# A transformer layer by Strassen-Winograd products: another order of the products in a step, S2 in block c's place, and slots refilled in the order of their release

**Profile.** The page is one execution under the profiler, slowest core; times in us unless marked ns, Lnnn a source line. Parts: engine busy times, 40 slices in busy tenths (PEclk is TensorE's granted clock), DMA queues, the critical chain, the costliest instruction groups (busy, mean ns, idle before and its releaser), DMA issues.

```text
span 4388.0 us, 71415 instructions; the slowest of 8 cores (4364.9 to 4388.0 us)
## 1 busy us (share of the span) xinstructions
PE 3422.2 (78%) x25248; PEld 2445.4 (56%) x25248; DVE 2555.0 (58%) x3004; ACT 1493.0 (34%) x3299; POOL 206.7 (5%) x424
## 2 busy tenths in 40 slices
PE   4688888984887738989874588773889988958977
PEld 2455665773555515666664355561666666846656
DVE  3655556766455666555655554566655557766566
ACT  3233333552333522222333133341333334523334
POOL 0000000000000000000001000000000000000000
PEclk8799999997998968999775799896999999978988
DMA  8355556894567984666885456797555558867788
GB/s 145 88 129 135 137 137 169 204 210 148 139 165 204 228 198 109 145 142 163 206 209 180 151 141 171 198 242 175 131 136 135 132 131 215 221 169 174 184 236 239
DMA packets 273307, 743.00 MB, mean 169 GB/s; under 512 B 22336, under 2 KB 177984, under 8 KB 214848
## 3 DMA queue, kind: packets, MB, share of 16 engines
q0 software_dynamic: 51264, 381.80, 44.1%
q1 hardware_dynamic: 221696, 356.63, 23.8%
HBM read 841.21 MB, written 207.62 MB: 239 GB/s over the span
## 4 chain that ended last, share of the span: by engine, by line
PE 52%; DMA 27%; DVE 10%; issue 5%; ACT 4%; SPq 1%; DVEq 0%; ACTq 0%; another core or an unknown queue 0%; POOL 0%; POOLq 0%
PE bk L771 31%; PE bk L870 19%; DMA raw<-w 7%; DMA xs<-x 4%; DMA raw<-wqkv 2%; DMA raw<-wo 1%; DMA xs<-xin 1%; DMA xs<-qd 1%; ACT fin L1045 1%; DMA xs<-xn_w3C 1%; DVE raw L1113 1%; DMA xn_w3A<-fin 1%; DVE xs L1168 1%; DVE xs L1170 1%; DVE xs L1208 1%
## 5 line engine op out<-in xcount | busy, mean ns | idle before, releaser
L870 PE MATMUL bk<-xs,raw 128*128 128x512 f16 x4352 | 1050.1, 403 | 344.9 <-DMA raw<-w 146.2
L870 PEld LDWEIGHTS bk<-xs,raw 128*128 128x128 f16 x4352 | 442.9, 103 | 912.6 <-issue 481.1
L771 PE MATMUL bk<-xs,wlb 128*128 128x256 f16 x5440 | 698.1, 284 | 88.2 <-ACT e1b L1008 88.1
L771 PE MATMUL bk<-xs,wla 128*128 128x256 f16 x5440 | 684.1, 280 | 104.4 <-ACT e1a L1008 104.4
L771 PE MATMUL bk<-xs,raw 128*128 128x256 f16 x4896 | 625.0, 279 | 59.8 <-DVE wlb L1082 50.6
L771 PEld LDWEIGHTS bk<-xs,wlb 128*128 128x128 f16 x5440 | 549.6, 102 | 191.0 <-issue 105.1
L771 PEld LDWEIGHTS bk<-xs,wla 128*128 128x128 f16 x5440 | 542.6, 100 | 200.5 <-issue 120.3
L771 PE MATMUL bk<-xs,wsum 128*128 128x256 f16 x3264 | 420.6, 281 | 256.4 <-DVE xs L1173 151.3
L771 PEld LDWEIGHTS bk<-xs,raw 128*128 128x128 f16 x4896 | 489.7, 100 | 142.3 <-issue 62.6
L771 PEld LDWEIGHTS bk<-xs,wsum 128*128 128x128 f16 x3264 | 326.5, 100 | 322.5 <-issue 264.3
L1107 DVE TENSOR_TENSOR raw<-raw 128x4096 f16<-128x4096 f16 x68 | 155.8, 2292 | 567.3 <-PE bk L771 531.5
(11 more groups left out here) (118 smaller groups left out, 3409.9 us busy)
## 6 DMA issues: line engine op xcount, KB each, us to landing
raw<-w POOLq DMA_DIRECT2D x192, 1024.0 KB, 12.1
raw<-wqkv POOLq DMA_DIRECT2D x48, 1024.0 KB, 12.5
raw<-wo POOLq DMA_DIRECT2D x32, 1024.0 KB, 13.3
s_w12A<-wsum SPq DMA_DIRECT2D x16, 1024.0 KB, 5.0
raw<-s_w12A POOLq DMA_DIRECT2D x16, 1024.0 KB, 8.1
x<-fin SPq DMA_DIRECT2D x64, 256.0 KB, 3.6
x<-xs SPq DMA_DIRECT2D x64, 256.0 KB, 4.4
xs<-x POOLq DMA_DIRECT2D x8, 2048.0 KB, 36.4
```

What stands on the lines that cost most here:

```text
L771: r = t.matmul(ps, wt[:, woff + 128 * c:woff + 128 * c + 128], mv[:, 256 * c:256 * c + 256], start=(first and c == 0), stop=(c == 7), skip ...
L870: r = t.matmul(ps, W[:, o:o + 128], xb[:, kk, :, c], start=(kk == 0 and c == 0), stop=(kk == 1 and c == 7))
```

**Starting point.**

| what | value |
|---|---|
| time, median of 3 runs | 4399.24 us (4397.46 to 4460.26) |
| the profiled execution, its own time | 4389.57 us |
| its span, slowest core | 4388.0 us |
| TensorE busy | 3422.2 us, 78% |
| VectorE busy | 2555.0 us, 58% |
| ScalarE busy | 1493.0 us, 34% |
| chain that ended last | TensorE 52%, DMA 27%, VectorE 10% |
| mean granted TensorE clock | 0.885 to 0.890 on all dies |
| DMA packets | 273307, of which 22336 under 512 B, 177984 under 2 KB |
| DMA raw<-w | 192 issues, 12.1 us from issue to landing (median) |

**Task.**

```python
def layernorm(x):                       # no gain, no bias
    return (x - mean(x)) / sqrt(var(x) + 1e-5)

def ffn(x, w12, b12, w3, b3):
    x1, x2 = split(x @ w12.T + b12, 2)  # 4096 -> 8192, then two halves
    return (silu(x1) * x2) @ w3.T + b3  # 4096 -> 4096

def attn(h, Wq, Wk, Wv, Wo):
    # 32 heads of 128 for q, 8 for k and v; rope and softmax over the heads of one token
    ...
    return out @ Wo

x = x + 0.5 * ffn(layernorm(x), w12, b12, w3, b3)
x = x + attn(layernorm(x), Wq, Wk, Wv, Wo)
x = x + 0.5 * ffn(layernorm(x), w12, b12, w3, b3)   # the same weights once more
```

**Change tried.**

- The first group's products come in the order 5, 1, 7, 6, 4 (S1, a, S3, S2, d); in step 0 in the order 1, 5, 7, 6, 4. Before it was 5, 1, 6, 4, 7.
- S3 = a - c is built in `wsum`, S2 = d - S3 is built in block c's buffer, and is stored from there.
- `slots()` gives each load the buffer that is released first by the order of the products, in place of the fixed rotation.
- The bias of w3 is added by ScalarE as it evicts products 1 and 7, and the factor 0.5 comes with the residual's addition; the two passes over each block are gone.
- Finals, and the statistics behind them, run one product later.
- x, the results and the gate's output lie in pieces of 512 columns and not of 256; the residual's load and store are one DMA each and not two.
- w12C and w3C read the S2 that w12A and w3A stored, in the place of block c: S1 = S2 + a, S3 = d - S2.

```diff
+def slots(projs):
+    last = {"c": 6, "d": 4, "a": 1, "s1": 6, "b": 2, "s": 3}
+    busy = [(-1, None, None)] * NRAW
+    for q, p in enumerate(projs):
+        for b, j in p.loads:
+            k = min(range(NRAW), key=lambda i: busy[i][0])
+            p.slot[(b, j)] = k
+            p.before[(b, j)] = busy[k][1:]
+            prev = busy[k]
+            n = 1 if prev[1] is None else prev[1].nth[prev[2]] + 1
+            p.nth[(b, j)] = n
+            busy[k] = (10000 * q + p.at[(last[b], j)].s, p, (b, j))
+    return [(b[1].nth[b[2]]) for b in busy]
...
-            order = (1, 5, 4, 6, 7) if j == 0 else ((5, 1, 7, 4, 6) if j == p.J - 1
-                                                   else (5, 1, 6, 4, 7))
+            if j == 0:
+                order = (1, 5, 7, 6, 4)
+            else:
+                order = (5, 1, 7, 6, 4)
...
+        third = "s1" if p.again else "c"
         for j in range(p.J):
-            for b in (("a", "c", "d") if j == 0 else ("c", "d", "a")):
+            for b in (("a", third, "d") if j == 0 else (third, "d", "a") if not p.again
+                      else (third, "a", "d")):
                 p.loads.append((b, j))
...
             def raw_load(g, n):
                 p, (b, j) = loads[n]
-                m = n - NRAW
-                if m >= 0:
-                    q, (c, i) = loads[m]
+                q, before = p.before[(b, j)]
+                if q is not None:
+                    c, i = before
                     if c == "c":
-                        g.wait_ge(mm, q.at[(7, i)].mm1)
+                        g.wait_ge(mm, q.at[(6, i)].mm1)
+                        g.wait_ge(s2st, 16 * q.s2[i])
+                    elif c == "s1":
+                        g.wait_ge(mm, q.at[(6, i)].mm1)
+                        g.wait_ge(dS, q.at[(7, i)].S)
                     elif c == "d":
                         g.wait_ge(mm, q.at[(4, i)].mm1)
+                        if not q.again:
+                            g.wait_ge(dS, q.at[(6, i)].S)
                     elif c == "a":
                         g.wait_ge(mm, q.at[(1, i)].mm1)
                         g.wait_ge(dS, q.at[(7, i)].S)
-                        g.wait_ge(dS, q.at[(6, i)].S)
...
-                            for b in p.by.get(s - 1, []):
+                            for b in p.by.get(s - 2, []):
                                 f = 16 * b.h + b.j
                                 a.wait_ge(dU, b.U)
...
-                    if p.scale != 1.0:
-                        v.wait_ge(af1, b.a1)
                     v.wait_ge(dU, b.U)
-                    v.wait_ge(rld[b.r], 32 * b.rld)
-                    v.tensor_add(rbuf(b.r), rbuf(b.r), zb[b.zb][:, :]).then_inc(dF, 1)
+                    v.wait_ge(rld[b.r], 16 * b.rld)
+                    v.scalar_tensor_tensor(rbuf(b.r), zb[b.zb][:, :], p.scale, rbuf(b.r),
+                                           ALU.mult, ALU.add).then_inc(dF, 1)
...
                 v.tensor_add(block4(3), block4(2), block4(0)).then_inc(dX, 1)
-                v.wait_ge(dX, p.dxT2r)
+                sub_blocks(v, 2, p.dxT2r)
                 v.tensor_sub(block4(4), block4(4), block4(3)).then_inc(dX, 1)
                 sub_blocks(v, 3, p.dxT4)
-                sub_blocks(v, 2, p.dxT2)
```

More of the change, by code:

```diff
@@ L32, with __init__ @@
 class Proj:
-    def __init__(self, name, J, kind, ln, scale=1.0):
+    def __init__(self, name, J, kind, ln, scale=1.0, again=None):
         self.name, self.J, self.kind, self.ln, self.scale = name, J, kind, ln, scale
+        self.again = again
+        self.s2name = again or name
+def slots(projs):
[11 more added lines that the diff above has]
+    return [(b[1].nth[b[2]]) for b in busy]
 def plan():
@@ L39, in plan @@
              Proj("qkv", 12, "qkv", True), Proj("wo", 8, "res", False, 1.0),
-             Proj("w12C", 16, "gate", True), Proj("w3C", 8, "res", False, 0.5)]
-    n = dict(mm=0, ev=0, S=0, L=0, Z=0, U=0, F=0, a1=0, a2=0, raw=0, k=0, pst=32, s2=0)
+             Proj("w12C", 16, "gate", True, again="w12A"),
+             Proj("w3C", 8, "res", False, 0.5, again="w3A")]
+    n = dict(mm=0, ev=0, S=0, U=0, F=0, a1=0, a2=0, k=0, pst=32, s2=0)
     zst = [0] * 6
@@ L72, in plan @@
             p.loads.append(("s", j))
[L73 to L77, removed]
+        p.slot, p.before, p.nth = {}, {}, {}
+        loads += [(p, key) for key in p.loads]
         for s, u in enumerate(p.units):
@@ L92, in plan @@
                 u.L = 4 * (u.k + 1)
-            if u.i in (5, 6, 7, 3):
+            if u.i in (5, 6, 7, 3) and not (p.again and u.i == 6):
                 n["S"] += 1
@@ L114, in plan @@
             if u.i == 6:
[L115 to L119, removed]
+                names = [("U2", j), ("U4", j), ("U3", j), ("C22", j)]
+            elif u.i == 4:
+                names = [("C21", j)]
             elif u.i == 2:
@@ L137, in plan @@
         for j in range(p.J):
-            n["s2"] += 1
+            if not p.again:
+                n["s2"] += 1
             p.s2[j] = n["s2"]
@@ L147, in plan @@
             j = u.j
-            last6 = u.i == 6 and j == p.J - 1
-            if (u.i == 7 and j != p.J - 1) or last6:
-                names = [("C22", 1, 1, (ZB5A, ZB5B)[j % 2]), ("C21", 1, 0, ZB4)]
+            if u.i == 6:
+                names = [("C22", 1, 1, (ZB5A, ZB5B)[j % 2])]
+            elif u.i == 4:
+                names = [("C21", 1, 0, ZB4)]
             elif u.i == 2:
@@ L156, in plan @@
                 names = []
-            for m, (nm, h, T, zb) in enumerate(names):
+            for nm, h, T, zb in names:
                 b = Block()
@@ L196, in plan @@
             p.by.setdefault(b.w, []).append(b)
-    return projs, loads
+    ends = slots(projs)
+    return projs, loads, ends
 def build_program():
     nc = bass.Bass("TRN2", target_bir_lowering=False)
-    projs, loads = plan()
-    nloads = len(loads)
+    projs, loads, ends = plan()
     xin = nc.dram_tensor("xin", [2, 2, 128, 8192], F32, kind="ExternalInput").ap()
@@ L218, in build_program @@
           for k in ("w12A", "w3A", "qkv", "wo", "w12C", "w3C")}
-    s2d = {p.name: nc.dram_tensor("s2_" + p.name, [p.J, 128, 4096], F16).ap() for p in projs}
+    s2d = {p.name: nc.dram_tensor("s2_" + p.name, [p.J, 128, 4096], F16).ap()
+           for p in projs if not p.again}
     p1d = {p.name: nc.dram_tensor("p1_" + p.name, [p.J, 128, 1024], F16).ap() for p in projs}
@@ L362, in wsrc_of, with rawb @@
             j = u.j
-            if u.i in (5, 6):
+            if u.i in (5, 7):
                 return wsum
-            key = {1: ("a", j), 4: ("d", j), 7: ("c", j), 2: ("b", j), 3: ("s", j)}[u.i]
-            return raw[p.raw[key] % NRAW]
+            key = {1: ("a", j), 4: ("d", j), 6: ("s1" if p.again else "c", j), 2: ("b", j),
+                   3: ("s", j)}[u.i]
+            return rawb(p, key)
+        def rawb(p, key):
+            return raw[p.slot[key]]
         def raw_wait(e, p, key):
-            n = p.raw[key]
-            e.wait_ge(wr[n % NRAW], 16 * (n // NRAW + 1))
+            e.wait_ge(wr[p.slot[key]], 16 * p.nth[key])
         with nc.Block("main") as blk:
@@ L578, in raw_load @@
                         g.wait_ge(mm, q.at[(3, i)].mm1)
-                if b == "s":
-                    if j == 0:
+                dst, done = raw[p.slot[(b, j)]][:, :], wr[p.slot[(b, j)]]
+                if b in ("s", "s1"):
+                    if j == 0 and not p.again:
                         g.wait_ge(s2st, 16 * p.ns2)
-                    g.dma_start(out=raw[n % NRAW][:, :], in_=s2d[p.name][j]
-                                ).then_inc(wr[n % NRAW], 16)
-                else:
-                    g.dma_start(out=raw[n % NRAW][:, :], in_=wsrc[p.name][j, blkno[b]]
-                                ).then_inc(wr[n % NRAW], 16)
+                    g.dma_start(out=dst, in_=s2d[p.s2name][j]).then_inc(done, 16)
+                else:
+                    g.dma_start(out=dst, in_=wsrc[p.name][j, blkno[b]]).then_inc(done, 16)
             @blk.gpsimd
@@ L658, in _ @@
                         if p.kind == "res":
-                            for b in p.by.get(s - 1, []):
+                            for b in p.by.get(s, []):
                                 if b.rld > 1:
-                                    sy.wait_ge(rst[b.r], 32 * (b.rld - 1))
+                                    sy.wait_ge(rst[b.r], 16 * (b.rld - 1))
                                     if prev_same_ring(p, b, projs):
@@ L665, in _ @@
                                     sy.wait_ge(mm, p.at[(1, p.J - 1)].mm1)
[L666 to L672, removed]
+                                sy.dma_start(
+                                    out=rbuf(b.r).rearrange("p (k n) -> p k n", k=2),
+                                    in_=ressrc[p.name][b.h, b.T].rearrange(
+                                        "p (k c n) -> p k c n", k=2, c=8)[:, :, b.j]
+                                ).then_inc(rld[b.r], 16)
```

(77 more changed lines are left out.)

121 lines of the change are left out of this document (54 added, 67 removed).

**After the run.** New time over old: 0.9266, so faster.

The kernel after takes 4077.07 us (median), and its ratio to the kernel before is 0.9266, 95% interval 0.9239 to 0.9293. That is 7.3% less, 323 us of the 4399.24 us. The profiled execution took 4077.33 us, its span is 4075.3 us.

A forecast was written before the change was run, and what follows sets the result against it. TensorE was taken to bound the first-group steps, held by product 1's wait for block a's load. Terms 180 + 75 + 30 + 5 - 30 = 260 us gave about 4140 us, range 4050 to 4290 us.

The forecast's parts named there:

- the early release: First-group steps: block a free after the second product in the new order, its load issued about 20 us earlier.
- TensorE's waits for block a: Product 1 of first-group steps: 55 waits of about 3.7 us for raw, 201 us in all; 180 us taken away.
- The slow product behind each wait: Product 1 after its wait: 8.48 against 7.07 us; 55 times about 1.4 us, 75 us gained.
- the two terms that the buffer choice serves: First-group product 1: 180 us of waits for raw and 75 us of slow product behind them, both taken away.
- The evictions: TensorE's e1a waits, 104.4 us: later finals, bias inside the eviction and fewer, larger pieces may give 30 us.
- The reuse of S2 in w12C and w3C: Removes 24 subtractions and 24 stores, hardly any on the path: 5 us gained.
- The starts of the projections: Products 7 then 6 wait for their sub-blocks in another order: about 5 us, six times, 30 us lost.
- The strongest case for a slower kernel: POOL queue: c's refill waits for S2 store, 201 us stay, 30 us added, about 4430 us; slower by over 2%: 0.04.

The follow-up runs named there:

- e1a: Not a run: a code name for one of ScalarE's evictions that TensorE waits for; these waits fell from 104.4 to 48.2 us.
- e1b: Not a run: a code name for the other of ScalarE's evictions that TensorE waits for; with e1a, waits fell from 192.5 to 95.4 us.

**Why the forecast held, and which of its terms were mis-sized.**

**The main cause.** Block a's load was issued too late, because its data went to the buffer that block c's product freed last in the step. In the kernel before it went out behind that product, one product ahead of its use:

```profile
329.62 1.05 POOL L585 DMA_DIRECT2D raw<-w  x2 [37.41 <-PE bk L771]
...
340.36 9.50 PE L870 MATMUL bk<-xs,raw 128*128 128x512 f16 x32 [5.17 <-DMA raw<-w]
```

With the choice of the buffer alone put into the kernel before, the kernel took 0.940 of its time, 6.0 of the 7.3 points; with the late reload put back into the kernel after (without the S2 reuse) it took 1.017 of it, where it takes about 0.933 without that. The forecast named this wait and this cure, and the measured 4077 us lie in its range (4050 to 4290 us), below its likeliest 4140 us. It put the early release down to the new order of the products as well, though; the order isn't needed for it: in the old order S3 has read block a while product 4 runs, 16 us ahead of the next product 1, and the load fits in there.

**TensorE's waits for block a, 201 us, of which the forecast took off 180 us.** All 201 us went. The load is now issued 25 us ahead of its use, and a step fell from 38.9 to 32.9 us.

**The slow product behind each wait, forecast 75 us gained.** The forecast had seen that product 1 behind a wait took 8.48 us in place of 7.07 us. This size held. The plain products took 1050.1 us of TensorE before and 975.4 us after, 74.7 us less; with the buffer choice alone it was 76.2 us less, 1.4 us for each of the 55 waits. The forecast left open why they were slow, and set beside them the clock of the stage, 0.95, which is a mean over 300 us. The rows around one wait have the granted clock at 0.50 for 5 us behind 5 us of idleness. With this, the two terms that the buffer choice serves were forecast at 255 us, and the buffer choice alone gave 6.0%, 264 us.

**The evictions, forecast 30 us gained.** This is the term that was furthest off on the side of the gain. TensorE's waits for ScalarE's evictions fell by 97 us, from 192.5 to 95.4 us (the forecast had counted only the 104.4 us of the waits for `e1a`, not those for `e1b`), and the matmuls with split weights behind them took 60.1 us less. Added up by windows over each projection, all of the fall in the waits is in the three projections that add the residual: w3A 68.4 to 26.6 us, wo 66.7 to 26.7 us, w3C 15.6 to 0.0 us. In the two gate projections the waits stayed, 41.8 and 41.4 us. Three parts of the change bear on this:

- *The bias.* With it put back as two passes over each block the kernel lost 58 us, and the waits rose to 213.3 us: 81.1 us in w3A, 46.1 us in w3C, none more in wo.
- *The statistics.* wo has no such bias passes, and its 40 us went all the same. The rows of wo show what changed: before, ScalarE made four passes over two results ahead of the eviction, and after, two passes over one. No run tried this alone.

```profile
2556.39 1.05 ACT L1059 ACTIVATE zb<-fin 128x1024 f16<-128x1024 f32 x1
...
2560.68 3.50 PE L771 MATMUL bk<-xs,wlb 128*128 128x256 f16 x16 [3.14 <-ACT e1b L1008]
```

```profile
2426.81 1.05 ACT L1089 ACTIVATE zb<-fin 128x1024 f16<-128x1024 f32 x1
...
2429.22 1.91 PE L806 MATMUL bk<-xs,wla 128*128 128x256 f16 x16 [1.26 <-ACT e1a L1047]
```

- *The gate's finals.* With them put back one product earlier the kernel lost 53 us, and the waits in the gate projections rose to 108.9 us. In the old order, with finals just as early, they were 41.8 us. So the later finals are no gain over the kernel before; they avert a loss that the rest of the change, most likely the new order, would have brought.

The earlier load of the residual gave nothing: 0.925 with it put back a product later, 0.9266 without, intervals overlapping.

**The reuse of S2 in w12C and w3C, forecast 5 us gained.** Some 27 us, from two times without an interval. In w3C, where part of it lies, TensorE's busy time is the same with and without it, and what falls is idle time, 15 us of it in the waits for split weights of the second group.

**The starts of the projections, forecast 30 us lost.** TensorE's waits for split weights rose by 122 us, in two places. The first place is the one that was forecast, and it came near its size: in the first groups these waits rose from 99.7 to 138.8 us. In step 0 the old order had product 4 there, which needs no split weights and ran while VectorE still built x; now product 7 stands there, and VectorE makes S3 only when all of x is built:

```profile
1058.27 3.57 PE L771 MATMUL bk<-xs,wsum 128*128 128x256 f16 x16 [7.91 <-DVE wlb L1082]
```

```profile
998.97 3.47 PE L806 MATMUL bk<-xs,wsum 128*128 128x256 f16 x16 [15.77 <-DVE wlb L1114]
```

The first row is w3A before, the second w3A after: 7.91 and 15.77 us (the old order had 0.78 us more in front of product 4), and the other starts look alike (qkv 16.3, wo 15.4, w12C 15.2, w3C 16.0 us). The second place was not foreseen, and the forecast put nothing there: in the second groups the same waits rose from 65.2 to 147.8 us. The largest is behind the first load of the saved sums (`u`) of w3A's second group, in the kernel after.

```profile
1297.38 7.98 SPq L747 DMA_DIRECT2D zb<-u_w3A  x1
...
1328.17 0.69 DVE L1196 TENSOR_TENSOR zb<-zb 128x1024 f16<-128x1024 f16 x1 [25.93 <-DMA zb<-u_w3A]
...
1332.74 3.57 PE L806 MATMUL bk<-xs,raw 128*128 128x256 f16 x16 [19.95 <-DVE wla L1114]
```

These 256 KB are issued at 1297.4 us, while DMA is busy 0.98 to 1.02 of its time until 1320 us, and land some 30 us later; VectorE idles 25.93 us and TensorE 19.95 us, and in 1320 to 1330 us the granted clock is back at 0.50. The second groups of qkv and wo open with waits of 14.8 and 17.2 us. VectorE's waits for `u` sum to 120.7 us in the kernel after against 29.3 us before and 45.9 us with the buffer choice alone. With the residual's load a product later they fall to 67.1 us, w3A's from 38.8 to 3.4 us; but VectorE waits for the residual in their place, and TensorE's waits for split weights in w3A's second group are 36.7 us there against 34.2 us. So what a timely load of `u` by itself would give stays open.

**The sum.** Taken off singly, reuse, bias and gate finals cost 27, 58 and 53 us, 138 us together; but the kernel after is only 59 us faster (0.9400 against 0.9266) than the buffer choice alone. If the single effects may be added, which was not tried, what is left, the order, S2 in c's place, the later statistics and the larger pieces, costs some 79 us net. That points the same way as the 111 us by which the waits for split weights exceed those of the buffer choice alone (286.7 against 175.5 us). The new order and the larger pieces (215573 packets against 273307) were not tried by themselves, and what each gives or costs stays open. That the time came within 63 us of the forecast is in part luck: evictions and reuse gave far more than the 35 us put down for them, and the second groups took back some 80 us that no term held. The strongest case for a slower kernel, that c's refill behind the S2 store would hold up the queue, did not come: that refill does wait for the store (13.74 us in the step at 412 us), but a whole step ahead of its need.

**What to carry to other kernels.**

With a ring of buffers in fixed rotation, ask for each load which read frees its buffer, and give the load that is needed soonest the buffer that is free first; here that alone was worth 6.0%. Price a recurring wait of TensorE by more than its idle time: here waits of 3.7 us brought 1.4 us of slow matmuls each, and waits of 4.1 us brought 2.1 us. On an engine that both evicts and finishes, put the finishing behind a result that is a product old. Reckon any new order by its first step and its handovers too, not only by its steady state: here TensorE's waits at the two rose by 122 us.

**What the runs showed of the hardware that was not expected.**

In the kernel before, TensorE's granted clock was at 0.50 for 5 us after a single idle stretch of 5 us, in the midst of a stage whose mean from 300 to 700 us was 0.95: a mean near 1 hid a product that took 9.50 in place of 7.07 us. And in the kernel after a load of 256 KB took 30.6 us to land, where loads of 1 MB for the next steps were in flight with it; the median of the 16 loads and stores of that tensor was 7.7 us, and the six such loads that open a second group had 4.7, 21.6 and 30.6 us (least, median, most).
